# A second buffer and an early load for the quantiser's blocks, with half as many of its steps inside attention

**Profiler page.** How to read it: one execution, slowest core, us unless ns; L and a number is a source line. 1 busy time by engine, 2 the same in 40 slices (tenths; PEclk the granted TensorE clock), 3 DMA queues, 4 the chain that set the end, 5 groups by cost and what they waited for, 6 DMA issues and landing times.

```text
span 6082.2 us, 36866 instructions; the slowest of 8 cores (6029.0 to 6082.2 us)
## 1 busy us (share of the span) xinstructions
PE 3337.2 (55%) x11596; PEld 1199.0 (20%) x11596; DVE 2779.6 (46%) x2646; ACT 1375.9 (23%) x1173; POOL 256.9 (4%) x426
## 2 busy tenths in 40 slices
PE   2444326555555555544454444444444479769886
PEld 1212112111111111111111111111111134213332
DVE  3545446677777777752545445444454420000000
ACT  3443440244455545541010000000000000220000
POOL 0000001000000000000010000000000000000000
PEclk9667658766667777766676777776777678667779
DMA  5232345311111111114565433343333333103332
GB/s 114 81 111 82 102 109 75 74 28 28 28 44 39 35 35 35 35 47 84 73 92 137 79 83 77 83 82 77 83 80 80 78 65 62 36 17 79 79 79 66
DMA packets 606622, 421.11 MB, mean 69 GB/s; under 512 B 533985, under 2 KB 542434, under 8 KB 600034
## 3 DMA queue, kind: packets, MB, share of 16 engines
q0 software_dynamic: 154720, 241.20, 19.8%
q1 hardware_dynamic: 451714, 177.56, 11.8%
HBM read 330.51 MB, written 117.44 MB: 74 GB/s over the span
## 4 chain that ended last, share of the span: by engine, by line
DVE 26%; DMA 23%; PE 23%; issue 11%; ACT 11%; SPq 4%; DVEq 1%; POOL 0%; ACTq 0%; POOLq 0%
DMA qw<-w 10%; DVE qw L472 5%; DVE u L906 5%; PE pq L1365 5%; DVE qsums L442 4%; PE pq L1242 4%; SPq L1355 4%; DMA w2h<-qw 3%; DMA w1h<-qw 3%; ACT u L918 3%; DVE qu L457 2%; PE pq L645 2%; ACT p4b L923 2%; PE pq L892 2%; DVE dsb L972 2%
## 5 line engine op out<-in xcount | busy, mean ns | idle before, releaser
L1242 PE MATMUL pq<-ln2x,ring 128*128 128x512 bf16 x2752 | 761.6, 441 | 656.7 <-DVE hn L1259 550.5
L442 DVE TENSOR_REDUCE qsums<-qw 128x32 f32<-128x2048 bf16 x192 | 438.6, 2285 | 1161.4 <-DMA qw<-w 1161.4
L1365 PE MATMUL pq<-hn,ring 128*128 128x512 bf16 x2048 | 564.6, 430 | 80.3 <-DMA ring<-w2h 37.6
L918 ACT ACTIVATE u<-u,abias_sb 128x2048 f32<-128x2048 f32 x192 | 384.2, 2001 | 604.5 <-DVE u L906 595.7
L1242 PEld LDWEIGHTS pq<-ln2x,ring 128*128 128x128 bf16 x2752 | 299.2, 110 | 1113.8 <-issue 972.4
L892 PE MATMUL pq<-qfm,kfm 128*128 128x512 bf16 x768 | 295.3, 526 | 401.3 <-DVE u L906 366.5
L472 DVE TENSOR_TENSOR qw<-qu,qscb 128x2048 bf16<-128x2048 bf16 x192 | 439.7, 2290 | 22.4 <-DVE qu L467 22.3
L457 DVE TENSOR_TENSOR qu<-qw,qrcp 128x2048 bf16<-128x2048 bf16 x192 | 440.2, 2293 | 20.4 <-DVE qrcp L454 0.5
L923 ACT ACTIVATE p4b<-u 128x2048 bf16<-128x2048 f32 x192 | 366.7, 1910 | 24.9 <-ACT u L918 0.4
L946 PE MATMUL pf4t<-p4b,vtm 128*128 128x512 bf16 x768 | 285.5, 512 | 155.7 <-DVE p4b L935 153.4
L1252 ACT ACTIVATE hn<-pq 128x512 bf16<-128x512 f32 x86 | 51.4, 597 | 1258.1 <-PE pq L1242 1258.1
(11 more groups left out here) (127 smaller groups left out, 3057.0 us busy)
## 6 DMA issues: line engine op xcount, KB each, us to landing
qw<-w POOLq DMA_DIRECT2D x192, 512.0 KB, 5.1
w1h<-qw SPq DMA_DIRECT2D x108, 512.0 KB, 2.6
xt<-x_all POOLq DMA_DIRECT2D x32, 1024.0 KB, 7.7
w2h<-qw POOLq DMA_DIRECT2D x64, 512.0 KB, 2.9
wob<-wo POOLq DMA_DIRECT2D x32, 512.0 KB, 9.6
w1h<-qw POOLq DMA_DIRECT2D x20, 512.0 KB, 3.1
xoq<-x_own POOLq DMA_DIRECT2D x8, 1024.0 KB, 5.8
wqh<-wq POOLq DMA_DIRECT2D x16, 512.0 KB, 7.9
```

What stands on the lines that cost most here:

```text
L442: red = P.emit("v", lambda e, qw=qw, qsums=qsums, w=w, ng=ng: e.reduce_sum(qsums[:, 0:ng].unsqueeze(2), qw[:, 0:w].rearrange("p (g k) -> p ...
L918: e.activation(out=u4[par][:, 0:BW], in_=u4[par][:, 0:BW], func=AF.Tanh, scale=CS, bias=abias[:, h * NBB + b: h * NBB + b + 1]),
L1242: off=off, tw=tw, bank=bank: e.matmul(pbank(bank, tw), rslice(base + dc)[:, hc * 128: hc * 128 + 128], ln2x[:, dc * OWN + off: dc * OWN + ...
L1365: off=off, tw=tw, bank=bank: e.matmul(pq4[:, bank * 512: bank * 512 + tw], rslice(sl)[:, ds * 128: ds * 128 + 128], hn[:, hc * OWN + off: ...
```

**Timings so far.**

| what | value |
|---|---|
| time, median of 2 runs | 6049.31 us (6019.95 to 6078.67) |
| the profiled execution: time, span of its slowest core | 6083.78 us, 6082.2 us |
| VectorE busy | 2779.6 us (46% of the span) |
| TensorE busy | 3337.2 us (55%) |
| VectorE idle before the quantiser's absolute sum, until its load landed | 1161.4 us, 147 times |
| share of the chain that ended last on the quantiser's loads | 10% |
| layer norm, k, v and q projections | 0 to 1140 us |
| attention (first query half, second half) | 1140 to 1738, 1738 to 2690 us |
| x reload, output projection and second layer norm | 2690 to 3262 us |
| first FFN product | 3262 to 5260 us |
| RMS norm, second FFN product | 5260 to 5420, 5420 to 6082 us |

**Task.**

```python
x = x + attn(layernorm(x), Wq, Wk, Wv, Wo, bo)   # rope, alibi, 30*tanh(s/30), causal softmax
x = x + ffn(layernorm(x), w_gate_up, w_proj)

def ternary_quant(w_fp32, g=64):
    w = w_fp32.astype(bfloat16)
    w_g = w.reshape(-1, g)
    scale = clip(mean(abs(w_g), -1, keepdims=True), 1e-08, None)
    q = clip(round(w_g / scale), -1, 1)
    w_hat = (q * scale).reshape(w.shape)
    return w + stop_gradient(w_hat - w)

def ffn(x, w_gate_up, w_proj):
    gate, up = split(x @ ternary_quant(w_gate_up).T, 2)
    hn = rms_norm(silu(gate) * up)
    return hn @ ternary_quant(w_proj).T
```

**Change tried.** The quantiser gets a second weight buffer with a load slot of its own, and blocks alternate between the two. When a block's generator ends, it issues the load of the next block, which waits only for the block before last. Attention takes a step at every second group instead of every one; the output projection takes three steps per unit instead of two. In the second FFN product the x1 reloads become 128 x 512 tiles, two ahead, released by the addition that reads them.

```diff
         qw0 = self.sbuf("Q", "qw0", [128, W], BF16)
+        qw1 = self.sbuf("Q", "qw1", [128, W], BF16)
-        self.qw = [qw0, qw0]
+        self.qw = [qw0, qw1]
-        self.qh = [qw0, qw0]
+        self.qh = [qw0, qw1]
...
-        self.qwsl = [_sl, _sl]
+        self.qwsl = [Slot(self.P, "qwl0"), Slot(self.P, "qwl1")]
...
-        ld = self.qwsl[par].load("g", lambda e, qw=qw, src=src, r=r, cc=cc,
-                                 w=w: e.dma_start(
-            out=qw[:, 0:w], in_=src[r:r + 128, cc:cc + w]))
+        if self.qld_for == i:
+            ld = self.qld_tok
+        else:
+            ld = self.qwsl[par].load("g", lambda e, qw=qw, src=src, r=r, cc=cc,
+                                     w=w: e.dma_start(
+                out=qw[:, 0:w], in_=src[r:r + 128, cc:cc + w]))
...
         self.qwsl[par].done(stok)
         self.qtok[blk["key"]] = stok
+        if self.qpos < len(self.qsched) and self.qld_for <= i:
+            nb_, ni = self.qsched[self.qpos], self.qidx
...
+            self.qld_tok = self.qwsl[np_].load(
+                "g", lambda e, nqw=nqw, nsrc=nsrc, nr=nr, ncc=ncc,
+                nw=nw: e.dma_start(
+                    out=nqw[:, 0:nw], in_=nsrc[nr:nr + 128, ncc:ncc + nw]))
+            self.qld_for = ni
...
                     prev_p4[par] = dn
-                    self.emit_quant_ops(1)
+                    if b % 2 == 0:
+                        self.emit_quant_ops(1)
...
                 prev_x1bq = m2
-                self.emit_quant_ops(2)
+                self.emit_quant_ops(3)
...
-        x1l = [self.sbuf("L4b", f"x1l{i}", [128, OWN], F32) for i in (0, 1)]
+        x1t = [self.sbuf("L4b", f"x1t{i}", [128, 512], F32) for i in (0, 1)]
...
+        emit_xload()
+        emit_xload()
...
                     prev_acc[bank] = e1
-                x1sl[dci % 2].done(prev_ob[(dci * NTC + NTC - 1) % 2])
+                    x1sl[xpar].done(e2)
+                    emit_xload()
```

More of the change, by code:

```diff
@@ L393, in quant_init @@
         self.qrcp = [qr0, qr0]
-        _sl = Slot(self.P, "qwl0")
         _st = Slot(self.P, "qst0")
         _sg = Slot(self.P, "qstg0")
-        self.qwsl = [_sl, _sl]
+        self.qwsl = [Slot(self.P, "qwl0"), Slot(self.P, "qwl1")]
         self.qssl = [_st, _st]
         self.qssl_g = [_sg, _sg]
+        self.qld_tok = None
+        self.qld_for = -1
         sched = []
@@ L488, in _quant_gen @@
         self.qtok[blk["key"]] = stok
+        if self.qpos < len(self.qsched) and self.qld_for <= i:
+            nb_, ni = self.qsched[self.qpos], self.qidx
+            np_ = ni % 2
+            nsrc = self.ap[nb_["src"]]
+            nw, nr, ncc = nb_["w"], nb_["r"], nb_["cc"]
+            nqw = self.qw[np_]
+            self.qld_tok = self.qwsl[np_].load(
[3 more added lines that the diff above has]
+            self.qld_for = ni
     def emit_quant_ops(self, k):
@@ L1335, in ffn, with emit_xload @@
         nds = DB2 // 128
+        xload = []
+        for db in range(ND2):
+            for ds in range(nds):
+                dci = db * nds + ds
+                for tc in range(NTC):
+                    off = tc * 512
+                    tw = min(512, OWN - off)
+                    gext = ([x1full, hn_last] + prev_bank) if db == 0 \
+                        else [x1full]
+                    xload.append((dci, off, tw, gext))
+        xtok = {}
+        xst = {"cur": 0}
+        def emit_xload():
+            k = xst["cur"]
+            if k >= len(xload):
+                return
+            dci, off, tw, gx = xload[k]
+            xtok[k] = x1sl[k % 2].load(
+                "g", lambda e, dci=dci, off=off, tw=tw, k=k: e.dma_start(
+                    out=x1t[k % 2][:, 0:tw],
+                    in_=self.ap["x1s"][dci * 128:(dci + 1) * 128,
+                                       off:off + tw]),
+                extra=gx)
+            xst["cur"] = k + 1
+        emit_xload()
+        emit_xload()
+        xpair = {"p": 0}
         for db in range(ND2):
             r0 = db * DB2
[L1338 to L1346, removed]
             last_mm = [None] * 4
@@ L1383, in ffn @@
                     opar = (dci * NTC + tc) % 2
+                    p = xpair["p"]
+                    xpair["p"] = p + 1
+                    xpar = p % 2
                     e1 = P.emit("v", lambda e, bank=bank, off=off, tw=tw,
@@ L1389, in ffn @@
                         inc="vp")
-                    e2 = P.emit("v", lambda e, dci=dci, off=off, tw=tw,
-                                opar=opar: e.tensor_add(
+                    e2 = P.emit("v", lambda e, tw=tw, opar=opar,
+                                xpar=xpar: e.tensor_add(
                         obuf[opar][:, 0:tw], obuf[opar][:, 0:tw],
-                        x1l[dci % 2][:, off:off + tw]),
-                        waits=[txs[ds], e1], inc="vp")
+                        x1t[xpar][:, 0:tw]),
+                        waits=[xtok[p], e1], inc="vp")
                     ot = P.dma("g", lambda e, dci=dci, off=off, tw=tw,
```

**After the run.** Run time went down by 3.7%.

The changed kernel takes 5833.07 us (median of 11 runs, 5777.4 to 5854.11) against 6033.18 us (10 runs, 6015.7 to 6079.8): a ratio of 0.9631, 95% interval 0.9589 to 0.9673. The two medians are 200 us apart, the ratio makes it about 220. That is faster, and the time lies in the predicted range, at its upper end; the gain is 53 to 60% of the predicted one.

A forecast was written before the change was run, and what follows sets the result against it. The quantiser's serial store-and-load round trip, not TensorE, was taken to pace the first FFN product. Gains of 170 there, 190 in attention and 30 in the projections, less 15, take 375 us off 6049: predicted 5680 us, between 5550 and 5840.

The forecast's parts named there:

- sum of two gains: Attention: vanishing load waits plus half the quantiser's VectorE work leaving; 60 us less in the first half, 130 in the second.
- the step that failed: First FFN product: blocks fall from 19.5 to some 16 us; 100 blocks plus 56 banks take 1830 us, gaining about 170.
- The store's landing: First FFN product: the store's landing leaves the quantiser's serial loop, so about 3.5 us of each block goes.
- its way to a slower kernel: Moved FFN blocks still cost 19.5 us as load and store slow each other (+180 us): about 6240 us; slower 0.04.
- The price of a bank once the blocks are done: End of the first FFN product: 56 banks left after the blocks, at 4.1 us each, take 230 us.
- called even: Output projection: eight more blocks, about 70 us of VectorE, are paid by shorter load waits; no change.
- 30 us forecast, 80 found: Layer norm and k, v, q projections: a few exposed loads vanish, perhaps 30 us less.
- The smaller x1 tiles: Second FFN product: x1 tiles may be late at its edges, 15 us more.

**Why the prediction was right in direction and too large in size.**

**The main cause of the gain is the second buffer with its early load.** Alone it makes the kernel 5.9% faster (5686.38 us, ratio 0.9413). The moved steps alone make it 3.1% slower (6216.98 us, ratio 1.0311), and put on top of the buffer they cost about 2% (ratio 0.9631 for both together). The whole change is the buffer's gain less the price of moving work into the FFN. The buffer and the early load were not tried apart.

**That the total fell into the range is partly luck.** The forecast was 375 us, with 170 of them from the first FFN product. On core 4, which was 234 us shorter, that product is 65 us longer; the projections, the output projection and the second FFN product gave 92 us more than forecast between them and hid part of it. Without these the median of 5833 us would have been near 5925, outside the range of 5550 to 5840.

**Attention: right in size, but not as a sum of two gains.** The forecast was 60 us less in the first half and 130 in the second, from the vanishing load waits and the moved work together. From the first score addition of each half, the first went from 599 to 543 us, the second, up to the x reload, from 959 to 822. The moved steps alone give all of it (1572 to 1377 us with one buffer), and the load waits vanish with them. The buffer alone gives 84 us, about the 80.1 us for which VectorE had waited there for loads; on top of it the moved steps are worth only 107.

**First FFN product: the step that failed.** The forecast said that 3.5 us of each block's 19.5 would go, as the load no longer waits for the store before it to land, leaving 16: 1600 us for 100 blocks and 230 for the rest, 1830 in all. It took 1822 and 176 us. The mechanism was right: the load still stood behind the store, and VectorE had nothing else queued. The store's landing left the loop, and that term was right too: GpSimd had stood 3.3 us per block in front of the load until it came (271.0 us for 82 loads). What failed is that the forecast took the load itself as unchanged. It became slower: 6.7 us from issue to landing with the store issued 0.5 us before it, 5.0 us with one buffer and the same 100 blocks, where the store has landed first. So the wait per block fell only from 9.6 to 8.2 us, and a block takes 18.2 us. The forecast had this slowing only as its way to a slower kernel, at no gain per block; it came out between. 16 more blocks at 18.2 us then ate the rest. The price of a bank once the blocks are done was off as well: the 357 us that it was read from, on the slowest core before, are for 1312 matmuls, 82 banks and not 88, so 4.4 us each and not 4.1, at a granted TensorE clock of 0.80; at 0.99 a bank took 3.5 us in both kernels.

The Trainium skill, page "DMA: Bandwidth & Descriptors", section "Issuing engines are not separate DMA queues", says that transfers run on the same 16 DMA engines and interleave, whoever issues them; the 6.7 against 5.0 us fits that, but no run here separates it from another cause of the slower load.

**That the queue's order was the limit there is shown.** With only the next load put ahead of the store on GpSimd's queue, in that stage alone, a block fell from 18.2 to 11.4 us, the stage from 1999 to 1329 us and the kernel to 5139.6 us (ratio 0.8518). Before the FFN the stores go through SyncE's queue, GpSimd is free to run ahead, and the waits for loads fell from 356 to 15 us by the change itself. The Trainium skill, page "DMA: Bandwidth & Descriptors", section "Rules for kernel authors", says to issue a load early and wait on its semaphore late; this run agrees, and adds that early is counted on the issuing queue.

**Output projection: called even, gained 23 us.** The forecast set eight more blocks, 70 us, against shorter load waits worth as much. The buffer alone takes the stage from 452 to 356 us: VectorE's waits for block loads fell from 96.8 to 11.5 us, and TensorE's for the output weights, which are issued from the same GpSimd queue behind block loads that wait for a store, from 62.1 to 29.6. The eight blocks moved in cost 73 us of these again (429 us). So the blocks' price was right, and the buffer's worth there was some 26 us too small.

**Projections: 30 us forecast, 80 found.** VectorE had waited 190.9 us for block loads there on the slowest core; only part of it was counted.

**What the moved steps cost.** Between the buffer alone and the whole change, on cores 4 to 7 of either trace, 24 blocks fewer in attention save 107 to 113 us, about 4.6 us each; 8 more in the output projection cost 64 to 74 us, about 8.8 each; 16 more in the first FFN product cost 187 to 195 us, about 11.9 each. The forecast compared stages with before, not a block's price in the place that it leaves with that in the place that it goes to. Attention was the cheapest place, since most of a block there fits into waits of VectorE; the FFN, paced by the blocks themselves, was the dearest. What moving does when the load is issued ahead of the store was not tried.

**Second FFN product: 15 us forecast, nothing found.** The smaller x1 tiles were forecast to be late at its edges. VectorE's additions do wait for them, 12.5 us on core 4, but the stage is no longer: 677 us before and 673 after on core 4, 662 and 660 on core 7.

```profile
L1430 DVE TENSOR_TENSOR obuf<-obuf,x1t 128x512 f32<-128x512 f32 x32 | 22.2, 692 | 14.3 <-DMA x1t<-x1s 12.5
```

**What to carry to other kernels.**

A second buffer hides a load only if the load is issued early, and on an in-order queue that means ahead of every transfer which waits for the work the load should run behind: here moving one issue in front of a store, on top of the buffer, was worth more than the buffer itself. Before moving background work between stages, price one unit in both places, in time and not in busy cycles: a unit that fits into waits cost about 4.6 us, the same unit about 11.9 where it set the pace. When a change has two parts, time each alone; here one was hiding the other's loss. And compare stages on one and the same core, at the same granted clock: between the slowest cores of the two traces the first FFN product seems 7 us longer and the second 12 us, on one core it is 65 us and nothing.

**What the runs showed of the hardware that was not expected.**

The second FFN product does not follow TensorE. Its windows on cores 1 and 3 of the kernel before, in one and the same execution:

```profile
5370.00:6031.00 661.00, 579.84 (x2048) 205.66 (x2046) 43.44 (x64) 0.00 (x0) 24.93 (x46) 0.78 0.31 74
```

```profile
5372.00:6036.00 664.00, 513.77 (x2048) 181.19 (x2047) 43.36 (x64) 0.00 (x0) 24.94 (x46) 0.95 0.32 73
```

The granted clock was 0.78 and 0.95, TensorE was busy 66 us less, and the stage was no shorter. What it does follow is the parity of the core: even-numbered cores take 672 to 677 us and odd ones 658 to 664, before and after; why is open. SyncE's 512 transposing loads for this stage go along with that: one takes 1.19 us (median) on every even core and 1.16 on every odd one, in both kernels. SyncE issues them one behind the other (timeline of the kernel after, core 4):

```profile
5249.56 25.64 SPq L1391 DMA_TRANSPOSE ring<-w2h  x20
```

Of the 512, 496 start within the stage, from 5126.4 to 5778.8 us, one every 1.32 us, which nearly fills its 673 us; no run changed them, so that they set the pace is read, not shown. The Trainium skill, page "Perfetto Trace Analysis", section "What \"DMA-bound\" means", names this sign: the issuing engine's track solid with DMA slices.

And TensorE's clock was higher where it worked more: in the first FFN product with blocks the granted clock was 0.72 at 18.2 us per block, with TensorE busy 915 of 1822 us, and 0.87 at 11.4, with 821 of 1143 (slowest core of either trace).
